# Counting on and above the diagonal, Hilbert keys before normalisation, head copies on two queues

### What does this kernel compute?

```python
def _sorted_indices(coords_bn3):
    q = _quantize(coords_bn3)
    qt = q[..., jnp.array([1, 0, 2])]
    keys = [_morton_key(q), _morton_key(qt), _hilbert_key(q), _hilbert_key(qt)]
    return [jnp.argsort(kk, axis=1) for kk in keys]
...
x = x + _L0_xattn_ref(ctx_4096, _layernorm(x, axis=-1), ...)
x = x + _L0_attn_ref(_layernorm(x, axis=-1), ...)
x = x + _L0_ffn_ref(_layernorm(x, axis=-1), ...)
```

### What does the change do?

Counting (`compare`, `count`): 28 key rows instead of 24 go to TensorE and ScalarE (`CMP`). Of each row only the tiles on and above the diagonal are compared (512, 384, 256 and 128 columns). ScalarE writes the signs to SBUF in bf16, and TensorE sums their columns with a vector of ones (`sum_columns`), which gives the counts below the diagonal. VectorE and GpSimd keep four rows, with two row buffers in place of four.

Order: VectorE forms the Hilbert keys before it normalises the features; inside a bit the operations wait by number (`mark`, `marked`) instead of each waiting for the one before. The transposition of the features and the centre products (`prepare(0, 0..3)`) move from before the counting into it. Morton operands come in two halves. GpSimd's weight loads move behind its masking of weights.

Heads: in pass 0 every second head copy is issued by GpSimd on its own queue.

```diff
-CMP = 3 * B
+CMP = 3 * B + 4
...
-        key_rows = take(4 * 2 * N).rearrange("p (s a n) -> p s a n", s=4, a=2)
+        key_rows = take(2 * 2 * N).rearrange("p (s a n) -> p s a n", s=2, a=2)
...
+        CMP_TILES = ((0,), (1, 3), (2,))
+        FT_AT, Z_AT = 2 * B + 1, 2 * B + 5
...
-            sp.wait_ge(S["chunk_out"], 16 * 2)
-            operands_in(0, 2 * B, "chunk_in")
+                sp.wait_ge(S["chunk_out"], 16 * (m + 1))
+                operands_in(B * m, B * (m + 1), f"chunk_in{m}")
...
-            for j in range(H0 + 1, H0 + 4):
-                key_rows_of(j)
-            for j in range(H0 + 4, 2 * B):
-                sp.wait_ge(S["dve_counted"], j - H0 - 3)
+            key_rows_of(H0 + 1)
+            for j in range(H0 + 2, 2 * B):
+                sp.wait_ge(S["dve_counted"], j - H0 - 1)
                 key_rows_of(j)
...
-            for i in range(HEAD_DMAS):
+            for i in range(0, HEAD_DMAS, 2):
                 heads_in(0, i)
...
+            heads_ready(pool, 0)
+            for i in range(1, HEAD_DMAS, 2):
+                head_in(pool, 0, i, "first_heads_in")
             form_x(0, 0, 0)
...
-            for j in range(4):
-                prepare(0, j)
-            def count(j, i4):
-                act.wait_ge(S["cmp_ready"], j + 1)
-                for nt in range(NT):
-                    ins = nc.scalar.activation(bank[i4 + nt][:, :], bank[i4 + nt][:, :], ACT.Sign,
-                                               accum_out=counts[:, bass.ds(NT * j + nt, 1)])
-                ins.then_inc(S["act_counted"], 1)
+            def count(j):
+                if j >= 2:
+                    act.wait_ge(S["col_done"], j - 1)
+                for part, tiles in enumerate(CMP_TILES):
+                    act.wait_ge(S["cmp_ready"], 3 * j + part + 1)
+                    for nt in tiles:
+                        ins = nc.scalar.activation(sign_tile(j, nt), compared(j, nt), ACT.Sign,
+                                                   accum_out=counts[:, NT * j + nt:NT * j + nt + 1])
+                    ins.then_inc(S["act_counted"], 1)
+            for j in range(CMP):
+                count(j)
+                if j == FT_AT - 1:
+                    prepare(0, 0)
+                if j == FT_AT + 1:
+                    prepare(0, 1)
+                if j == Z_AT + 1:
+                    prepare(0, 3)
...
-            def compare(j, i4):
-                freed(pe, j, "act_counted")
-                for nt in range(NT):
-                    for L, R in ((LA, RA), (LB, RB)):
-                        ins = nc.tensor.matmul(bank[i4 + nt][:, :], cols(L, N * j + 128 * nt, 128), cols(R, N * j, N),
-                                               start=(L is LA), stop=(L is LB))
-                ins.then_inc(S["cmp_ready"], 1)
+            def compare(j):
+                for part, tiles in enumerate(CMP_TILES):
+                    if j >= 2:
+                        pe.wait_ge(S["act_counted"], 3 * (j - 2) + part + 1)
+                    for nt in tiles:
+                        for L, R in ((LA, RA), (LB, RB)):
+                            ins = nc.tensor.matmul(compared(j, nt), cols(L, N * j + 128 * nt, 128),
+                                                   cols(R, N * j + 128 * nt, N - 128 * nt), start=(L is LA), stop=(L is LB))
+                    ins.then_inc(S["cmp_ready"], 1)
+            def sum_columns(j):
+                pe.wait_ge(S["act_counted"], 3 * j + 3)
+                for tile in range(1, NT):
+                    for nt in range(tile):
+                        ins = nc.tensor.matmul(column_sums(j, tile), cols(sign_tile(j, nt), 128 * (tile - nt), 128), ones16[:, 0:1],
+                                               start=(nt == 0), stop=(nt == tile - 1))
+                ins.then_inc(S["col_done"], 1)
...
+            for j in range(CMP):
+                if j == B:
+                    pe.wait_ge(S["chunk_in1"], 16 * 4)
+                if j == 2 * B:
+                    pe.wait_ge(S["split_in"], 16)
...
+                    pe.wait_ge(S["chunk_h_in"], 16 * 4)
+                compare(j)
+                if j >= 2:
+                    sum_columns(j - 2)
+                if j == FT_AT:
+                    pe.wait_ge(S["own_ready"], 1)
+                    prepare(0, 0)
+                if j == Z_AT:
+                    pe.wait_ge(S["fT_lo"], 1)
+                    prepare(0, 1)
+                    prepare(0, 2)
...
-            inverse_root(2)
-            for u in range(HALVES):
-                ins = v.tensor_scalar(FX[:, u, :], X[:, u, :], mv[:, u, 0:1], rstd[:, u:u + 1], ALU.subtract, ALU.mult)
-            ins.then_inc(S["f0_ready"], 1)
...
+            words(XH)
...
-                link(v.tensor_scalar(t1, H[0], 31 - bit, 31, SHL, SAR))
-                link(v.scalar_tensor_tensor(H[0], t1, low, H[0], AND, XOR))
...
+                marked(h0)
+                x = mark(v.tensor_tensor(mix, H[0], H[1], XOR))
+                marked(x)
+                o = mark(v.tensor_tensor(either, mix, mask[1], OR))
...
-            cut(slice(0, 32), chunks_h, "chunks_h_done")
+            cut(slice(0, 64), chunks_h, "chunks_h_done")
+            inverse_root(2)
+            for u in range(HALVES):
+                ins = v.tensor_scalar(FX[:, u, :], X[:, u, :], mv[:, u, 0:1], rstd[:, u:u + 1], ALU.subtract, ALU.mult)
+            ins.then_inc(S["f0_ready"], 1)
...
+                if i == 0:
+                    dve.wait_ge(S["fT_hi"], 1)
+                    fT_low(0)
...
+            link(v.tensor_tensor(counted[:, :, 1:NT], counted[:, :, 1:NT],
+                                 column_sums(0, 1, 3 * CMP).rearrange("p (j n) -> p j n", n=NT - 1), ALU.subtract))
```

More of the change, by code:

```diff
@@ L166, in build @@
         neg_ident = sb("neg_ident", [128, 128], BF16)
+        ones16 = sb("ones16", [128, 2], BF16)
         mx = sb("mx", [128, 2, BH * HEADS], BF16)
@@ L176, in build @@
         stage = sb("stage", [128, 2, 512], F32)
-        chunk_words = sb("chunk_words", [128, 192], F32)
+        curve_masks = sb("curve_masks", [128, 3 * 64], F32)
+        chunk_words = sb("chunk_words", [128, 256], F32)
         SET = 2 * BH * HEADS * SW + 2 * BH * SW + 2 * BH * NPAD
@@ L211, in build @@
         take = carver(arena, 4 * CMP * N)
-        key_rows = take(4 * 2 * N).rearrange("p (s a n) -> p s a n", s=4, a=2)
+        key_rows = take(2 * 2 * N).rearrange("p (s a n) -> p s a n", s=2, a=2)
         low_dif = take(8 * N).rearrange("p (s n) -> p s n", s=8)
[L214 to L218, removed]
+        words_at = carver(stage.rearrange("p a n -> p (a n)").bitcast(BF16), 0)
+        XK, T1, T2, XH = (words_at(3 * 64).bitcast(I32).rearrange("p (w a j) -> p w a j", w=3, a=2) for _ in range(4))
+        T3 = words_at(4 * 64).bitcast(I32).rearrange("p (c j) -> p c j", c=4)
+        T4 = curve_masks[:, :].bitcast(I32).rearrange("p (c j) -> p c j", c=3)
+        points_at = carver(zT[:, 1, :].bitcast(BF16), 0)
+        split = points_at(2 * 64).rearrange("p (c j) -> p c j", c=2)
+        xyz, xyz_r, xyz_up = (points_at(3 * 32).rearrange("p (c j) -> p c j", c=3) for _ in range(3))
+        xyz_q = points_at(3 * 32).bitcast(I32).rearrange("p (c j) -> p c j", c=3)
         to_points = take(3 * 128)[0:3 * B, :]
@@ L410, in heads_ready, with heads_before, head_in @@
             past(eng, q, "sc_ready")
-        def head_in(eng, q, i):
+        def heads_before(q):
+            return 16 * (HEAD_DMAS * q - HEAD_DMAS // 2)
+        def head_in(eng, q, i, done="heads_in"):
             m, h = i % M, i // M
@@ L416, in head_in @@
             bs, parts = (slice(0, BH), slice(0, 2)) if q else (slice(0, 2), slice(1, 2))
-            eng.dma_start(keys[q % 2][r, bs, parts, h, :], s_hl[r, bs, parts, :]).then_inc(S["heads_in"], 16)
+            eng.dma_start(keys[q % 2][r, bs, parts, h, :], s_hl[r, bs, parts, :]).then_inc(S[done], 16)
         def unit_out(eng, q, i, done):
@@ L429, in build, with compared, sign_tile, column_sums @@
         Y_BANK = (4, 5)
+        FOLD_BANK = (0, 4)
+        FT_BANK = (7, 6, 6, 6)
+        CMP_TILES = ((0,), (1, 3), (2,))
+        FT_AT, Z_AT = 2 * B + 1, 2 * B + 5
+        signs = (F1[:, :, :].rearrange("p a n -> p (a n)").bitcast(BF16), at[:, :, :].rearrange("p a n -> p (a n)").bitcast(BF16))
+        def compared(j, nt):
+            base, at_col = ((0, 0), (1, 0), (2, 0), (1, 384))[nt]
+            return bank[3 * (j % 2) + base][:, at_col:at_col + N - 128 * nt]
+        def sign_tile(j, nt):
+            first = (0, 512, 896, 1152)[nt]
+            return signs[j % 2][:, first:first + N - 128 * nt]
+        def column_sums(j, tile, n=1):
+            return bank[6][:, 3 * j + tile - 1:3 * j + tile - 1 + n]
         @block.sync
@@ L484, in key_rows_of @@
                 row = flat[:, N * j:N * j + N]
-                sp.dma_start(key_rows[:, i % 4, :, :],
+                sp.dma_start(key_rows[:, i % 2, :, :],
```

(183 more changed lines are left out.)

20 lines of the change are left out of this document (9 added, 11 removed), and 2 rows, old and new, of the table S.

### Where does the old version spend its time?

One profiled execution on the slowest core, in us unless ns is written; L12 is line 12 of the kernel. 1 busy time (PEld: TensorE's weight loads), 2 busy tenths in 40 slices (PEclk: granted clock), 3 DMA queues, 4 the chain that ended last, 5 costly groups with the idle time before them and its releaser, 6 DMA issues.

```text
span 600.2 us, 15653 instructions
## 1 busy us (share of the span) xinstructions
PE 488.0 (81%) x5295; PEld 315.2 (53%) x5300; DVE 476.0 (79%) x1533; ACT 346.8 (58%) x741; POOL 381.1 (64%) x460
## 2 busy tenths in 40 slices
PE   1767773658877998799999889999988888888967
PEld 1733331135534665455577566668755455666746
DVE  6888399966999776998877687887899589779751
ACT  7439996663575664646566465556554653654151
POOL 9640398026555888667888866777877978776000
PEclk9979998876999998999999899999995979998988
DMA  3200541237665253138245677726574111110000
GB/s 81 41 19 5 132 140 20 72 91 304 236 222 195 100 121 71 32 114 253 87 105 139 180 232 226 232 64 158 124 224 157 54 35 38 51 44 17 1 0 36
DMA packets 54062, 66.82 MB, mean 111 GB/s; under 512 B 8934, under 2 KB 41626, under 8 KB 53960
## 3 DMA queue, kind: packets, MB, share of 16 engines
q1 hardware_dynamic: 42484, 57.86, 33.1%
q10 hardware_dynamic: 10464, 7.77, 4.1%
q0 software_dynamic: 1040, 0.25, 0.3%
HBM read 36.84 MB, written 21.38 MB: 97 GB/s over the span
## 4 chain that ended last, share of the span: by engine, by line
POOL 50%; issue 20%; DVE 16%; PE 6%; SPq 4%; DMA 2%; ACT 1%; POOLq 1%; DVEq 0%
POOL xq L685 26%; POOL at L703 21%; DVE arena L1427 5%; DVE arena L1448 2%; SPq L417 2%; PE bank L1030 2%; PE bank L1037 1%; POOL arena L720 1%; DMA arena<-split_scratch 1%; POOL arena L657 1%; DVE arena L1388 1%; DVE arena L1385 1%; DVE arena L1386 1%; DVE arena L1383 1%; POOL arena L723 1%
## 5 line engine op out<-in xcount | busy, mean ns | idle before, releaser
L703 POOL TENSOR_TENSOR at<-ex,rs 120x336 f32<-120x336 f32 x172 | 130.5, 759 | 106.7 <-DVE rs L1570 106.4
L685 POOL TENSOR_TENSOR xq<-arena 128x480 f16<-128x480 f32 x172 | 178.0, 1035 | 26.3 <-ACT arena L773 21.1
L902 ACT ACTIVATE ex<-bank 120x336 f32<-120x336 f32 x172 | 77.4, 450 | 162.7 <-PE bank L1183 106.4
L1559 DVE TENSOR_REDUCE mx<-bank 120x16 bf16<-120x336 f32 x172 | 85.4, 497 | 73.0 <-PE bank L1175 71.5
L1195 PE MATMUL bank<-ident,at 120*84 120x120 f32 x688 | 108.5, 283 | 24.4 <-POOL at L703 23.7
L910 ACT COPY atT<-bank 84x480 f32<-84x480 f32 x172 | 95.2, 554 | 21.4 <-PE bank L1195 20.4
L1175 PE MATMUL bank<-arena,xq 128*128 128x84 f16 x1376 | 89.8, 212 | 14.3 <-DMA arena<-arena 8.6
L1195 PEld LDWEIGHTS bank<-ident,at 120*84 120x84 f32 x688 | 71.6, 126 | 55.9 <-POOL at L703 49.5
L1209 PE MATMUL bank<-atT,val 106*32 106x120 f32 (+1 forms) x1376 | 94.3, 288 | 0.9 <-DVE ymax L1584 0.8
L1175 PEld LDWEIGHTS bank<-arena,xq 128*128 128x128 f16 x1376 | 77.0, 103 | 29.4 <-POOL xq L685 10.9
L1563 DVE TENSOR_REDUCE sm<-ex 120x16 f32<-120x336 f32 x172 | 84.6, 492 | 0.0
(11 more groups left out here) (204 smaller groups left out, 630.6 us busy)
## 6 DMA issues: line engine op xcount, KB each, us to landing
perm_scratch<-arena SPq DMA_DIRECT2D x24, 512.0 KB, 3.6
arena<-perm_scratch SPq DMA_DIRECT2D x24, 512.0 KB, 5.4
val<-value_scratch SPq DMA_DIRECT2D x86, 105.0 KB
val<-value_scratch SPq DMA_DIRECT2D x86, 52.5 KB
arena<-split_scratch SPq DMA_DIRECT2D x8, 512.0 KB, 5.3
arena<-arena SPq DMA_DIRECT2D x48, 66.0 KB
value_scratch<-stage ACTq DMA_DIRECT2D x10, 256.0 KB, 5.0
arena<-FX SPq DMA_DIRECT2D x32, 64.0 KB, 2.2
```

What stands on the lines that cost most here:

```text
L685: ins = g.tensor_tensor(out, src, cen, ALU.subtract)
L703: g.tensor_tensor(by_head(at[0:ROWS, k, :]), by_head(ex[0:ROWS, k, :]), spread(heads(rs[0:ROWS, k, :]), SPAN), ALU.mult).then_inc(S["a_rea ...
L902: nc.scalar.activation(ex[0:ROWS, k, :], bank[k][0:ROWS, 0:BH * COLS], ACT.Exp, scale=HEAD_SCALE)\
L1559: v.tensor_reduce(heads(mx[0:ROWS, k, :]), score_columns(k), AX.X, ALU.max).then_inc(S["mx_done"], 1)
```

### What were the times without the change?

| what | value |
|---|---|
| time, median of 3 runs | 602.8 us (602.31 to 603.59) |
| time of the profiled execution | 601.97 us |
| its span | 600.2 us |
| mean granted clock of TensorE | 0.935 of full speed |
| busy: PE, DVE, ACT, POOL | 81%, 79%, 58%, 64% of the span |
| chain that ended last: POOL, issue, DVE, PE | 50%, 20%, 16%, 6% |

### What did the forecast say?

The prediction took the ranks, set by ScalarE's and VectorE's counting, and then the head copies as what the window steps wait for: 16 us from the ranks plus 2 us from the copies, 18 us in all, giving 585 us, range 577 to 595.

### Faster or slower?

Faster: a run takes 2.7% less time than it did.

The changed kernel takes 587.2 us (median of 4 runs, 584.92 to 589.2) where the kernel before took 603.19 us (median of 4, 602.31 to 605.01): ratio 0.973, 95% interval 0.9685 to 0.9775, 16 us. The execution that was profiled is the slowest of the four (589.2 us). When both kernels were run again, it was 587.26 us against 605.38, 18 us.

A forecast was written before the change was run, and what follows sets the result against it.

The forecast's parts named there:

- The ranks were forecast 16 us earlier: Before the first window step: ranks near 89 us of the trace instead of 104.70, 16 us earlier.
- the landing of the Hilbert operands: Before ScalarE's last twelve counting rounds: the key parts for TensorE's comparisons were forecast to land near 62 us.
- The keys left as forecast: Hilbert keys formed ahead of normalisation, waiting less for each other: their split, sent at 58.47 us before, leaves near 52.
- the forecast had 29: Start of counting, no longer waiting for the transposed features: estimated near 29 us.
- a little wait: ScalarE reaches the Hilbert operands at 60 us and waits briefly for their landing near 62.
- the 86 forecast: VectorE's counting ahead of the ranks: four rounds instead of eight, with only two row buffers, end near 86 us.
- A round of ScalarE: ScalarE's counting: a round shrinks from 2.49 to about 1.92 us, at some 0.74 ns a column; 28 make 54 us.
- the forecast's sum: ScalarE's path to the ranks: after the operands, twelve rounds (23 us) and 2.5 us of copies, ending at 88 us.
- The head copies were forecast at 2 us: Before the first scores: eight copies on each of two queues end 5 us sooner, of which 2 us was taken.
- The forecast that nothing behind gives the gain back: Behind the ranks and head copies: the whole 18 us gain was claimed to last to the kernel's end.
- The feared way to slower: TensorE in counting: rounds over 3 us, 28 ending near 118 us, kernel about 614 us; slower overall had chance 0.09.

### Why was the prediction right?

It said 585 us (577 to 595); 587.2 was measured. The mechanism was the one forecast: less counting on each engine and earlier keys bring the ranks earlier, and a second queue shortens the row of head copies. But its terms were mis-sized, some one way and some the other, so that the sum came within 2 us of the time is partly luck.

**Main cause.** The ranks, for which the whole kernel waits, come at 92.2 us of the trace instead of 104.7, and the first window step loses most of the wait for the head copies, another 4 to 5 us. At the ninth window step (GpSimd's ninth normalising operation) the two traces taken of the changed kernel are 17.85 and 17.9 us ahead of the kernel before.

**The ranks were forecast 16 us earlier; it was 12.5 (13.6 in a second trace).** They are the later of two paths, VectorE's rounds and ScalarE's, so the parts do not add up. Three runs each took one part back:
- With VectorE's eight rounds kept, in the new order and with two row buffers, the ranks came at 104.5 us and the kernel took 599.1 us.
- With the 768 left-out columns per round given back to ScalarE as idle work they came at 103.0 us, and it took 597.9 us.
- With the Hilbert keys formed as before, in order and waits, they came at 98.2 us, and it took 595.5 us.

The smaller parts of the change, such as the Morton operands in two halves, were not undone alone.

**The term that was mis-sized most is the landing of the Hilbert operands**, the key parts that TensorE compares in the last twelve rounds. The keys left as forecast (near 52 us; 51.5 measured), and ScalarE was through its first sixteen rounds at 59.9 us, as forecast, counting from 31.4 us on where the forecast had 29 and the kernel before 40.0. But the operands were put at 62 us and landed at 65.4 (64.3 in the second trace). The write back to memory took 6.1 us beside a 512 KB row load issued just ahead of it (4.6 to 5.0 in four other traces with the same order); in the one trace with that load behind it, it took 3.55 us, and the ranks came at 89.1 us. That kernel took 583.1 us, which is not clear of the noise around 587.2. Then TensorE, idle for 8 us, needed 2.31 us for the eight comparisons of the first round, at a granted clock of 0.50 (1.2 GHz), against 1.09 us of a later one at 1.00 (2.4 GHz); the forecast had no term for this. ScalarE waited 8.06 us for all this, where the forecast had a little wait. VectorE's four rounds ended at 87.9 us, near the 86 forecast, and were not the last.

**A round of ScalarE was forecast at 1.92 us and took 1.65.** The two lines that the forecast quotes, 0.58 us for 512 columns and 0.74 ns a column, would give 1.75; the 1.92 is the mean round before, 2.49 us with its waits, less 768 columns at 0.74 ns. The starts in one round (67.98, 68.56, 69.02, 69.27 and 69.63 us) give 0.86 ns a column between 512 and 128 columns (0.58 and 0.25 us), so narrow tiles gain more. The Trainium skill, page "ScalarE: Activation LUTs", section "Step-by-step: what each stage is for", gives 0.833 ns an element whatever the function; this trace agrees within its reading. Twelve rounds and the copies took 23.5 us instead of 25.5. These 2 us saved against a start 5.5 us late (67.98 us, where the forecast's sum has 62.5) leave the ranks some 3 us later than forecast.

**The head copies were forecast at 2 us; they are worth 4 to 5 in the trace.** From the ranks to the first scores the kernel before needs 29.3 us, the changed kernel 25.0 us in both its traces. With all sixteen copies on one queue it needed 29.8 us, and took 593.7 us, 6.5 more. The forecast let the copies end 5 us sooner and took 3 us off, because the last sorted batch would be the last wait and GpSimd would issue more slowly. GpSimd is the slower issuer, 6.85 us for its eight against SyncE's 5.94, and its row is what the first scores now stand behind: its first window operation begins when its eighth copy has been issued, 22.8 us behind the ranks, where with no copies to issue it began 21.1 us behind. So the step was right in kind, but it cost far less than 3 us. The clock adds little: without the 4.9 us of idling for the copies TensorE kept 2.4 GHz in the first steps of one trace, and about 1 us more was gained there by the ninth step; in the second trace the granted clock fell (to 0.62 and 0.81 in two stretches of 6 us) and nothing more was gained.

**The forecast that nothing behind gives the gain back** held in one trace (18.2 us ahead at the last step) and not in the other (12.6 us). In that one TensorE waited 2.6 to 2.7 us for head copies at the starts of all three later passes and went on at a lower granted clock (0.50 to 0.60 in the 4 us behind each); why the copies landed late there is open. Over eight runs the kernel's times spread from 583.7 to 590.1 us.

**The feared way to slower, a TensorE that does not keep up, did not occur.** The forecast feared a round of over 3 us on TensorE. At 2.4 GHz it took 1.09 us for the comparisons and 0.14 us for the sums, less than ScalarE's 1.65. Once the operands were there ScalarE waited for only 0.45 and 0.54 us more in its twelve rounds, and lengthening its operations lengthened the round to 2.38 us. At 1.2 GHz TensorE's round was 2.46 us, more than ScalarE's, so the margin hangs on the clock.

### What carries over to other kernels?

Where two engines share a count, the gain is the smaller of what both paths allow. So shorten the work of the one, move work to it, and then look at what feeds it, here a small write and read through memory that stood behind a large load in the same queue. Rows of small copies issued by one engine ahead of a pipeline are a serial wait of their own (here 16 at 0.7 us); a second queue nearly halves it (11.8 us to 6.85). But the engine that takes over half of them starts its own work later: here GpSimd's issuing is what the first scores wait for now, so giving it more of the copies should not help, though no run tried it.

### What did the runs show of the hardware?

VectorE's comparing operation (128x512, f32, two inputs from SBUF) takes 0.67 us from start to start where GpSimd is not at work, and 1.03 to 1.10 us where it is; the timeline of VectorE in the changed kernel:

```profile
75.38 0.74 DVE L1506 SCALAR_TENSOR_TENSOR arena<-arena,own 128x512 f32<-128x512 f32 x1
...
76.05 0.75 DVE L1506 SCALAR_TENSOR_TENSOR arena<-arena,own 128x512 f32<-128x512 f32 x1
...
83.94 1.10 DVE L1506 SCALAR_TENSOR_TENSOR arena<-arena,own 128x512 f32<-128x512 f32 x1 [3.10 <-POOL arena L687]
...
84.97 1.16 DVE L1506 SCALAR_TENSOR_TENSOR arena<-arena,own 128x512 f32<-128x512 f32 x1
...
86.07 1.17 DVE L1506 SCALAR_TENSOR_TENSOR arena<-arena,own 128x512 f32<-128x512 f32 x1
```

GpSimd's part is slowed in the same way: eight of its operations took 5.38 us from 67.77 us on (0.67 each), while VectorE stood still, and four took 3.56 us, the first of them alone and the others beside VectorE; in the kernel before 28 in a row beside VectorE took 29.85 us (1.07 each). An estimate from these: done in turn the two operations of a tile would take 1.34 us (0.67 and 0.67), side by side they take 1.10: sharing the comparison out between these two engines, as the eight rounds of the kernel before did, gains a fifth, not a half. The Trainium skill, page "SBUF — State Buffer", section "Who interferes with whom", says that a VectorE instruction with two SBUF inputs contends with a GpSimd instruction that reads SBUF; the trace agrees, with 1.10 us against 0.67.

TensorE's granted clock differed behind waits for head copies: behind 2.62 us of idling eight score matmuls took 0.74 us and the next 4.2 us ran at 0.50, behind 1.28 us they took 0.49 us and the next 4.5 us ran at 1.00. The length of the wait alone does not tell which: in the second trace the first scores took 0.47 us behind 1.30 us of idling, and then, behind another 1.36 us, the third step's took 0.58 and the fourth's 0.76 us.
